# Coupling matrices built transposed and scaled by column; 14x14 blocks taken out and put back by DMA patterns

**Profile.** The page is one execution under the profiler, slowest core; times in us unless marked ns, Lnnn a source line. Parts: engine busy times, 40 slices in busy tenths (PEclk is TensorE's granted clock), DMA queues, the critical chain, the costliest instruction groups (busy, mean ns, idle before and its releaser), DMA issues.

```text
span 9113.3 us, 197149 instructions
## 1 busy us (share of the span) xinstructions
PE 8190.3 (90%) x64514; PEld 7095.0 (78%) x64514; DVE 6053.0 (66%) x17886; ACT 4114.5 (45%) x11394; POOL 5256.4 (58%) x8964
## 2 busy tenths in 40 slices
PE   6989889998999999998999989989899899999998
PEld 5877777877777777777777777777777777777776
DVE  5667666666666666666666666666666666666665
ACT  3444444444444444444444444444444444444443
POOL 4556555565655555555656555555555555555554
PEclk8989989889888898888988889889888899898888
DMA  1101111111010110101101101111010111110100
GB/s 42 19 14 19 17 17 19 16 17 19 14 19 16 17 18 14 19 16 18 18 15 18 19 14 19 16 17 19 14 19 16 17 19 16 17 19 14 19 16 12
DMA packets 948182, 159.82 MB, mean 18 GB/s; under 512 B 918869, under 2 KB 931958, under 8 KB 946776
## 3 DMA queue, kind: packets, MB, share of 16 engines
q1 hardware_dynamic: 947160, 146.25, 9.8%
HBM read 82.57 MB, written 63.62 MB: 16 GB/s over the span
## 4 chain that ended last, share of the span: by engine, by line
PE 53%; POOL 21%; DVE 16%; issue 8%; POOLq 1%; DMA 0%; ACT 0%; SPq 0%; DVEq 0%; ACTq 0%
PE bank L510 21%; POOL inv_tmp L1060 8%; POOL inv L1063 5%; PE bank L610 5%; PE bank L480 4%; PE bank L394 4%; PE bank L427 4%; DVE l_ L1322 3%; PE bank L500 3%; PE bank L436 2%; POOL rn L1036 2%; POOL oss L1079 2%; PE bank L504 2%; PE bank L493 1%; DVE y L1344 1%
## 5 line engine op out<-in xcount | busy, mean ns | idle before, releaser
L1060 POOL TENSOR_TENSOR inv_tmp<-lanes,inv 63x12 f32<-63x12 f32 (+5 forms) x3072 | 1512.5, 492 | 220.7
L1043 POOL TENSOR_TENSOR l<-l_,mask 98x392 f32<-98x392 f32 x512 | 484.8, 947 | 1501.0 <-DVE l_ L1322 1501.0
L1063 POOL TENSOR_TENSOR inv<-inv,inv_tmp 63x12 f32<-63x12 f32 (+5 forms) x3072 | 1149.7, 374 | 240.7
L510 PE MATMUL bank<-xn,lt 128*98 128x98 f32 x8192 | 988.1, 269 | 197.6 <-issue 165.5
L1268 DVE SCALAR_TENSOR_TENSOR yc<-raw,conv_w,yc 128x196 f32<-128x196 f32 x3072 | 1144.3, 427 | 23.9 <-ACT yc L788 23.9
L510 PEld LDWEIGHTS bank<-xn,lt 128*98 128x98 f32 x8192 | 936.7, 184 | 225.4 <-issue 174.9
L1344 DVE TENSOR_TENSOR y<-bank,mask 98x392 f32<-98x392 f32 x1024 | 576.4, 563 | 578.3 <-PE bank L510 577.1
L1077 POOL TENSOR_TENSOR oss<-oss,eps_head 98x8 f32<-98x8 f32 x256 | 51.6, 202 | 1545.3 <-DVE oss L1389 1545.3
L427 PE MATMUL bank<-hT,w_qkv 128*128 128x196 f32 x4096 | 883.2, 364 | 0.0
L870 ACT ACTIVATE w_<-bank,small_c 98x256 f32<-98x256 f32 x512 | 243.1, 475 | 1236.4 <-PE bank L510 1236.4
L427 PEld LDWEIGHTS bank<-hT,w_qkv 128*128 128x128 f32 x4096 | 766.2, 215 | 0.0
(11 more groups left out here) (174 smaller groups left out, 20191.8 us busy)
## 6 DMA issues: line engine op xcount, KB each, us to landing
xT<-in_x SPq DMA_DIRECT2D x64, 588.0 KB, 3.9
inverses<-inv SPq DMA_DIRECT2D x256, 96.5 KB
xc<-inverses SPq DMA_DIRECT2D x256, 96.5 KB
out<-out_t SPq DMA_DIRECT2D x64, 196.0 KB
h_kept<-h SPq DMA_DIRECT2D x64, 196.0 KB
blocks<-lc SPq DMA_DIRECT2D x256, 48.2 KB
lanes<-blocks SPq DMA_DIRECT2D x256, 48.2 KB
w_qkv<-in_w_qkv SPq DMA_DIRECT2D x1, 2048.0 KB
```

The lines of the kernel that those rows point to most:

```text
L510: mm = pe.matmul(into[0:C, h_ * w:(h_ + 1) * w], lhsT(h_), rhs(h_), start=True, stop=True)
L1043: nc.gpsimd.tensor_tensor(l14[:, c], l_[:], over(mask[:, LOWER, :], QH, 1), ALU.mult).then_inc(sem["l14_ready"], 1)
L1060: nc.gpsimd.tensor_tensor(taken, over(lanes[:, j + 1:, j], j, 2), over(x[:, j, 0:j], n, 1), ALU.mult).then_inc(sem["inv_step"], 1)
L1063: nc.gpsimd.tensor_tensor(x[:, j + 1:, 0:j], x[:, j + 1:, 0:j], taken, ALU.subtract).then_inc(sem["inv_step"], 1)
```

**Old kernel.**

- time, median of 3: 9108.83 us (9095.49 to 9114.08)
- the profiled execution: its span: 9113.3 us
- PE busy: 8190.3 us, 90%, 64514 instructions
- DVE busy: 6053.0 us, 66%
- ACT busy: 4114.5 us, 45%
- POOL busy: 5256.4 us, 58%
- chain that ended last, by engine: PE 53%, POOL 21%, DVE 16%, issue 8%
- DMA: 947160 packets of the kernel's own queue, 9.8% of 16 engines
- `xT<-in_x`, 588.0 KB: 3.9 us from issue to landing
- granted clock, 4000 to 5000 us: 0.88; PE busy 907.03 us of the 1000

**Computes.**

```python
q = _l2norm(q) * DK ** (-0.5)
k = _l2norm(k)

def step(S, xs):
    q_t, k_t, v_t, g_t, b_t = xs
    S = S * jnp.exp(g_t)[..., None, None]
    kv = jnp.einsum('bhk,bhkv->bhv', k_t, S)
    S = S + jnp.einsum('bhk,bhv->bhkv', k_t, (v_t - kv) * b_t[..., None])
    o_t = jnp.einsum('bhk,bhkv->bhv', q_t, S)
    return (S, o_t)
S0 = jnp.zeros((b_, HV, DK, DV), jnp.float32)
_, oT = jax.lax.scan(step, S0, (qT, kT, vT, gT, bT))
```

**Modification.** The decay sums are formed the other way round (`upto` and `above` swap places), so that the matrices come out transposed at once, and masked at their diagonal by the mask in `bm`. The factor `b2` is now one of columns: ScalarE spreads it over a masked matrix `bm` (`spread_b2`), VectorE multiplies the decays with it (`eb`), and one multiplication for each pair of heads gives both matrices, `mp`, from one matmul result. The transposes of `l_` and `p_`, their reads `lt` and `pt`, the masking and the packing of blocks are gone. The right sides `rv` and the carried state take other factors to match. The rows of `mp` go to DRAM whole, and a DMA pattern picks the 14x14 blocks; the block inverses go back into zeroed matrices in DRAM, and DMAs bring whole rows into `xn` and `xt`. So `expand` and `expand_t` are gone, and 16 DMAs in the prologue zero the matrices. The norms of the next group now come after 7 steps of the inversion, not 10.

```diff
-SPLIT = 11
+SPLIT = 8
...
+def by_lane(ap, plane):
+    return bass.AP(tensor=ap.tensor, offset=plane * NA * PLANE, ap=[[BLOCK, NB * NA], [ROW, BK], [1, BK]])
+def by_row(ap, plane, c, n):
+    return bass.AP(tensor=ap.tensor, offset=(plane * NA + c * QH) * PLANE,
+                   ap=[[ROW, C], [PLANE, n * QH], [1, C]])
...
             def to_lanes(b, p):
-                sp.wait_ge(sem["lc_ready"], value(b, "lc_ready", 2 * (p + 1)))
-                sp.dma_start(shuffled(t["blocks"], BK, by_lane=False), lc[:]).then_inc(sem["blocks_out"], 16)
-                sp.wait_ge(sem["blocks_out"], value(b, "blocks_out", 16 * (p + 1)))
-                sp.dma_start(lanes[:], shuffled(t["blocks"], BK, by_lane=True)).then_inc(sem["lanes_loaded"], 16)
+                for c in range(NC):
+                    sp.wait_ge(sem["mp_ready"], value(b, "mp_ready", 2 * nth(p, c)))
+                    sp.dma_start(by_row(t["blocks"], 0, c, 1), mp[:, p, c, :, 1, :]).then_inc(sem["blocks_out"], 16)
+                sp.wait_ge(sem["blocks_out"], value(b, "blocks_out", 32 * (p + 1)))
+                sp.dma_start(lanes[:], by_lane(t["blocks"], 0)).then_inc(sem["lanes_loaded"], 16)
             def from_lanes(b, p):
                 sp.wait_ge(sem["inv_t_ready"], value(b, "inv_t_ready", p + 1))
-                sp.dma_start(shuffled(t["inverses"], 2 * BK, by_lane=True), inv[:].rearrange("p i r j -> p i (r j)")
-                             ).then_inc(sem["inv_out"], 16)
-                sp.wait_ge(sem["inv_out"], value(b, "inv_out", 16 * (p + 1)))
-                sp.dma_start(xc[:].rearrange("p a r j -> p a (r j)"), shuffled(t["inverses"], 2 * BK, by_lane=False)
-                             ).then_inc(sem["inv_back"], 16)
+                for r in range(2):
+                    sp.dma_start(by_lane(t["inverses"], r), inv[:, r]).then_inc(sem["inv_out"], 16)
+                if not (isinstance(b, int) and b == 0 and p < 2):
+                    sp.wait_ge(sem["u2_psum"], value(b, "u2_psum", 2 * (p - 1)) if p > 1 else
+                               value(b - 1, "u2_psum", 2 * (NP + p - 1)))
+                sp.wait_ge(sem["inv_out"], value(b, "inv_out", 32 * (p + 1)))
+                for r, dst in enumerate((xn, xt)):
+                    sp.dma_start(dst[:, p % 2].rearrange("p c h n -> p (c h) n"), by_row(t["inverses"], r, 0, NC)
+                                 ).then_inc(sem["inv_back"], 16)
...
+                sp.wait_ge(sem["zeroed"], 1)
+                for k in range(2 * NA):
+                    sp.dma_start(bass.AP(tensor=t["inverses"].tensor, offset=k * PLANE, ap=[[ROW, C + 1], [1, ROW]]),
+                                 full["mp"][0:C + 1].rearrange("p a c h r n -> p (a c h r n)")[:, 0:ROW]
+                                 ).then_inc(sem["inv_zeroed"], 16)
+                sp.wait_ge(sem["inv_zeroed"], 32 * NA * 1)
...
-                for c in range(NC):
-                    mm = pe.transpose(bank[5][0:C, c * 128:(c + 1) * 128], qk[:, p, 1, c * C:(c + 1) * C], ident[:])
-                mm.then_inc(sem["kt_psum"], 1)
+                pe.transpose(bank[5][0:C, 0:128], qk[:, p, 1, 0:C], ident[:]).then_inc(sem["kt_psum"], 1)
...
-                    pe.wait_ge(sem["lt_ready"], value(b, "lt_ready", nth(p, 0)))
-                pe.matmul(bank[4][0:C, 0:QH * C], upto_all, gs[:, c], start=True, stop=True
+                    pe.wait_ge(sem["decays_ready"], value(b, "decays_ready", nth(p, 0)))
+                pe.matmul(bank[4][0:C, 0:QH * C], above_all, gs[:, c], start=True, stop=True
                           ).then_inc(sem["decays_psum"], 1)
             def pairs(b, p, c):
...
                 for kk in range(2):
                     rows = slice(kk * DH, (kk + 1) * DH)
-                    qT, kT = (qk[rows, p, r, c * C:(c + 1) * C] for r in range(2))
-                    pe.matmul(bank[5 + kk][0:C, 0:C], kT, kT, start=True, stop=True)
-                    mm = pe.matmul(bank[5 + kk][0:C, C:2 * C], qT, kT, start=True, stop=True)
+                    mm = pe.matmul(bank[5 + kk][0:C, 0:2 * C].rearrange("p (r n) -> p r n", r=2),
+                                   qk[rows, p, 1, c * C:(c + 1) * C], qk[rows, p, :, c * C:(c + 1) * C],
+                                   start=True, stop=True)
                 mm.then_inc(sem["pairs_psum"], 1)
-            def turn_squares(b, p, c):
...
                     pe.wait_ge(sem["xn_ready"], value(b, "xn_ready", nth(p, c)))
-                four(bank[2 * c + lv], lambda h_: lt[:, p, c, h_, :], lambda h_: xn[:, par, c, h_, :], C
+                four(bank[2 * c + lv], lambda h_: mp[:, p, c, h_, 1, :], lambda h_: xn[:, par, c, h_, :], C
...
             def decays(b, p, c):
                 if c == 0 and not is_first(b, p):
-                    act.wait_ge(sem["p_part"], before(b, p, "p_part", 4))
+                    act.wait_ge(sem["eb_ready"], before(b, p, "eb_ready", 2))
                 act.wait_ge(sem["decays_psum"], value(b, "decays_psum", nth(p, c)))
                 nc.scalar.activation(e_[:, c], quad(bank[4], C), ACT.Exp).then_inc(sem["decays_ready"], 1)
-            def read_lt(b, p, c):
...
+            def spread_b2(b, p, c):
+                if c == 0 and not is_first(b, p):
+                    act.wait_ge(sem["eb_ready"], before(b, p, "eb_ready", 2))
+                act.wait_ge(sem["b2_ready"], value(b, "b2_ready", p + 1))
+                for h_ in range(QH):
+                    nc.scalar.activation(bm[:, c, h_, :], upto, ACT.Copy, scale=b2[:, c, h_:h_ + 1]
+                                         ).then_inc(sem["b2_spread"], 1)
             def turn_inverse(b, p):
                 if not is_first(b, p):
...
-            def expand(b, p):
...
                     tanh_conv(*a, 1)
+                    spread_b2(*a, 0)
                 read_state(b, p)
                 read_o0(b, p)
+                if a:
+                    spread_b2(*a, 1)
                 if n:
                     turn_inverse(*n)
-                if a:
-                    read_lt(*a, 0)
...
-            def blocks_of(b, p, c):
...
             def invert(b, p, part):
-                per = 2 * BK - 3
-                x = inv[:, :, 0]
+                per = 2 * BK - 2
+                x, low = inv[:, 0], lanes[:].rearrange("p i j -> p j i")
                 if part == 0:
                     pool.wait_ge(sem["lanes_loaded"], value(b, "lanes_loaded", 16 * (p + 1)))
                     if not is_first(b, p):
-                        pool.wait_ge(sem["inv_out"], before(b, p, "inv_out", 16))
-                    nc.gpsimd.tensor_tensor(x, eye_lane[:], lanes[:], ALU.subtract).then_inc(sem["inv_step"], 1)
+                        pool.wait_ge(sem["inv_out"], before(b, p, "inv_out", 32))
+                    nc.gpsimd.tensor_tensor(x, low, lower_lane[:], ALU.mult).then_inc(sem["inv_step"], 1)
                 for j in range(1, SPLIT) if part == 0 else range(SPLIT, BK - 1):
                     n = BK - 1 - j
                     taken = inv_tmp[:, 0:n * j].rearrange("p (i m) -> p i m", i=n)
-                    pool.wait_ge(sem["inv_step"], value(b, "inv_step", per * p + 2 * j - 1))
-                    nc.gpsimd.tensor_tensor(taken, over(lanes[:, j + 1:, j], j, 2), over(x[:, j, 0:j], n, 1), ALU.mult
+                    pool.wait_ge(sem["inv_step"], value(b, "inv_step", per * p + (2 * j if j > 1 else 1)))
+                    nc.gpsimd.tensor_tensor(taken, over(low[:, j + 1:, j], j, 2), over(x[:, j, 0:j], n, 1), ALU.mult
                                             ).then_inc(sem["inv_step"], 1)
-                    pool.wait_ge(sem["inv_step"], value(b, "inv_step", per * p + 2 * j))
+                    if j == 1:
+                        nc.gpsimd.memset(diagonal, 1.0).then_inc(sem["inv_step"], 1)
+                    pool.wait_ge(sem["inv_step"], value(b, "inv_step", per * p + 2 * j + 1))
                     nc.gpsimd.tensor_tensor(x[:, j + 1:, 0:j], x[:, j + 1:, 0:j], taken, ALU.subtract
                                             ).then_inc(sem["inv_step"], 1)
-            def expand_t(b, p):
...
+                V.tensor_tensor(by_key(irk[:]), over(sse[:, :, 2:4], 2, 3), rk, ALU.mult
+                                ).then_inc(sem["scale_step"], 1)
+                if not is_first(b, p):
+                    dve.wait_ge(sem["b2_spread"], before(b, p, "b2_spread", NA))
+                dve.wait_ge(sem["scale_step"], value(b, "scale_step", 5 * p + 1))
+                V.tensor_tensor(by_key(b2[:]), by_key(brk[:]), rk, ALU.mult).then_inc(sem["b2_ready"], 1)
                 V.tensor_scalar(by_key(rqh[:, p]), rq, DH ** -0.5, None, ALU.mult).then_inc(sem["scale_step"], 1)
-                dve.wait_ge(sem["scale_step"], value(b, "scale_step", 4 * p + 1))
-                V.tensor_tensor(by_key(b2[:]), by_key(brk[:]), rk, ALU.mult).then_inc(sem["scale_step"], 1)
-                dve.wait_ge(sem["scale_step"], value(b, "scale_step", 4 * p + 2))
```

(99 more changed lines are left out.)

108 lines of the change are left out of this document (32 added, 76 removed).

**After the run.** The edit cost 2.4% of the run time.

The changed kernel took 9323.39 us (median of 4 runs, 9310.57 to 9331.56), against 9104.33 us for the kernel before in the same runs: a ratio of 1.0239, with a 95% interval of 1.0225 to 1.0254. It is slower by 2.4%, though TensorE executes 6400 instructions fewer.

A forecast was written before the change was run, and what follows sets the result against it. TensorE was taken to set the pace, held up by waits for norms and coupling matrices and by the slow clock after them. 9109 - 370 - 250 + 130 gave 8620 us, between 8300 and 9020.

The forecast's parts named there:

- The removed transposes, 370 us: TensorE, each slot: 16 transposes and one key transpose gone, about 1.4 us of 35.6, or 370 us over 256 slots.
- the whole sum: Whole kernel: 9109 - 370 - 250 + 130, or 8620 us.
- The waits and the slow clock that were to come back, 250 us: TensorE: transposed copies no longer awaited, norms some 2.5 us earlier on GpSimd; 1 us a slot back, 250 us.
- The spreading of the factor: ScalarE spreads before VectorE multiplies, on the way to the carried state and ahead of the inverse's turn; about 1.5 us a slot.
- the 130 us: Added time: inverse arriving about as before or 1 us later, felt in an image's first slot, plus the prologue's zeroing.
- The return of the inverse: Inverses through DRAM: twice the packets out, whole rows in, 3.5 and 4.5 us; arrival about as before or 1 us later.
- the 614 KB of the estimate: Inverse's return from DRAM: 614 KB come in as whole rows instead of 96.5 KB.
- The strongest way to the slower side: Small-piece DMAs: 12 us a round trip, not 8; TensorE idles 4 us more per slot, then slow; 9450 us; slower 0.14.

**Why the prediction was wrong.**

**What decided the time: TensorE's clock.** The changed kernel runs TensorE at 1.2 GHz for about 3430 us, the kernel before for about 2130 us. With transposes of a constant that nobody reads put where TensorE waits, and nothing else changed, the changed kernel took 8985.37 us instead of 9323.39, 1.2% below the kernel before instead of 2.4% above it, at a granted clock of 0.929 instead of 0.816. TensorE's idle time hardly changed (1068.4 to 1015.6 us). What fell is the time of the real work, as in the products of `u` with `mp`, the same 8192 instructions in both, from 1174.0 to 959.5 us. That the clock fell is the main cause of the slower time.

**The removed transposes, 370 us.** I took 16 transposes and one of the keys out of each slot and let the kernel's time fall by as much. The removal is real, 4096 transposes that had 511.4 us of TensorE's busy time to themselves, but its busy time rose by 71.1 us, as the rest ran slower. This is the step that failed first: work taken from TensorE was counted one for one as time. The fall of the clock, worth at least the 338 us between the two times above, is about half of the miss of 703 us; the count does not hold at an equal clock either. With such transposes in both kernels, at 0.929 and 0.924, they took 8985.37 and 9079.22 us, so the change is worth about 94 us there, where the whole sum had said 490. In their traces TensorE's busy time without the added transposes is 417 us smaller in the changed kernel (7481 against 7899 us), and 342 us of that come back as idle time and added transposes (1508 against 1166 us). The added transposes are not equal in the two (5588 and 2794), so 94 us is a comparison of two kernels and not a price of the change alone.

**The waits and the slow clock that were to come back, 250 us.** The wait for the coupling matrices did vanish, 391.0 us, and an image's last two slots became 4.2 us shorter together. But TensorE waits 219.1 us for the carried state, 115.8 us for the carried right side and 201.5 us for the two scaled inputs (51.2 us before). Its idle time grew by 145.4 us. This step had the wrong sign. In the first slot of an image, where the kernel before ran its end at a granted clock of 1.00, waits of 0.46, 0.43 and 1.54 us stand in place of 0.44 and 0.37; the clock fell to 0.50 in the last of them, and the end of the slot took 13.9 us in place of 10.2. In the second slot it took 12.7 in place of 9.5.

**The spreading of the factor.** I saw that it "lies on the way to the carried state" and gave it 1.5 us. ScalarE took 1.18 us for four of them; but this entered the sum with no wait of TensorE, the 130 us being given to the inverse and the prologue. This was the term left out. With the state, the carried right side and the scaled inputs put ahead of the spreading and the new matrices, the kernel took 9170.87 us, so the order costs about 150 us. TensorE's idle time was 100 us longer in that run and its busy time 269 us shorter, so the order, too, costs through the clock.

**The return of the inverse.** The estimate was 3.5 us out and 4.5 us back. The trace shows 4.48 us to the issue of the rows in one slot, and 8.81 us in all in the slot before it; the kernel before took 6.28 us at most and then 2.06 us of spreading. Size and direction were nearly right (the 614 KB of the estimate are 600.2 KB in the unit in which the 96.5 KB beside them are given). With the rows read from a tensor of zeros, without the wait for the write of the inverse, the kernel took 9274.09 us, so this wait costs 0.5% in the order of the changed kernel. It costs more once the clock or the order is mended: 95 us with the carried state first (9170.87 to 9076.15 us), 62 us beside the added transposes (8985.37 to 8923.81 us). The strongest way to the slower side, as I named it, a round trip of 12 us, did not come about; that the time came out near it is luck, as the clock fell for another reason. Its 9450 us are not the sum of its terms either: 4 us in each of 256 slots are 1024 us on top of 8620.

**What stays open.** With the carried state first and the rows read from zeros without the wait, both together, the kernel took 9076.15 us, at a clock of 0.842, and TensorE still waited some 490 us at the start of slots for rows or for issue. How much of that is the inversion on GpSimd, how much ScalarE, which turns the inverse behind the spreading, and how much the 600 KB of rows, was not tried apart. Nor was it tried apart which of the three waits made the clock fall. The Trainium skill ("DMA: Bandwidth & Descriptors", section "Specifications") asks for at least 512 bytes in a transfer for full rate; here a packet has 270 bytes on average (340.70 MB in 1263286 packets), and no run with larger ones was made.

**What to carry to other kernels.**

Where TensorE's clock swings between its two levels, work taken from it is not a saving by itself: first see in the granted clock of each stretch whether the waits that remain will let the clock fall, and price the rest of the stretch at the lower level. Then ask what TensorE will wait for next once the work is gone. A new step between two engines is costly where a queue in fixed order puts older, more urgent work behind it, so put the state that the next product needs ahead of the preparation for a later slot. A few transposes of a constant in the waits tell, in one run, whether the clock is part of a loss. They can understate it, as they take time themselves: in the kernel before they raised the clock from 0.883 to 0.924 and saved 22 us.

**What the runs showed of the hardware.**

The granted clock fell behind three short waits, 0.46, 0.43 and 1.54 us within 4.4 us, and not only behind a long one: it went from 1.00 to 0.50 in the third and stayed there for some 9 us, in which TensorE was busy for 8.75. With waits of 0.44 and 0.37 us in the same place the kernel before kept 1.00. And 5588 transposes of a constant, some 22 a slot, made the whole kernel 3.6% faster (9323.39 to 8985.37 us), with TensorE busy for 7973.8 us instead of 8261.4.
